# A wait on GpSimd for the landing of its last scatters, ahead of the end of its program

## What was changed

GpSimd's program gets four waits behind its last scatter: each is for one of the semaphores `put_out` at its last value. SyncE's four waits, which are for the same values, stay.

```diff
                 if n + LEAD < TILES:
                     gather(n + LEAD)
                 scatter(n)
+            for k in range(4):
+                wait(pool, put_out[k], 16 * len(range(k, TILES, 4)))
```

## The computation

```python
def reference(x, ctx_2048, w, u, router_w, gate_w, up_w, down_w):
    x = x + wkv(64, 64, 256, w, u, layernorm(x), ctx_2048)   # a scan over the 64 time steps
    h = layernorm(x)
    # ffn(h):
    logits = einsum('th,eh->te', h, router_w)
    top_vals, top_idx = top_k(logits, 2)
    weight, expert = softmax(top_vals)[:, 0], top_idx[:, 0]
    act = silu(einsum('th,eih->eti', h, gate_w)) * einsum('th,eih->eti', h, up_w)
    out_e = einsum('eti,ehi->eth', act, down_w)
    return x + out_e[expert] * weight
```

## Baseline

| | us |
|---|---|
| median of 3 runs (lowest to highest) | 248.21 (248.19 to 248.98) |
| the profiled execution, its own time | 248.3 |
| its span in the trace | 246.5 |
| TensorE busy | 187.0 |
| VectorE busy | 170.2 |
| GpSimd busy | 146.1 |
| ScalarE busy | 104.3 |

### Profiler output for the unedited kernel

One profiled execution on the slowest core, in us unless ns is written; L12 is line 12 of the kernel. 1 busy time (PEld: TensorE's weight loads), 2 busy tenths in 40 slices (PEclk: granted clock), 3 DMA queues, 4 the chain that ended last, 5 costly groups with the idle time before them and its releaser, 6 DMA issues.

```text
span 246.5 us, 3679 instructions
## 1 busy us (share of the span) xinstructions
PE 187.0 (76%) x824; PEld 127.8 (52%) x825; DVE 170.2 (69%) x487; ACT 104.3 (42%) x271; POOL 146.1 (59%) x146
## 2 busy tenths in 40 slices
PE   0334788797977979740419999999999999999940
PEld 0222356666554655620305776766776676677620
DVE  1688889999999999779842556556565565656420
ACT  2563776976959564243401332332332223233100
POOL 1183587695967864205366476776777677673340
PEclk9999997987978597855556999999999999999995
DMA  6468285519696575205013232332332333242100
GB/s 211 156 221 299 81 247 168 198 44 317 181 316 195 186 230 161 100 3 173 3 53 98 63 106 88 109 95 78 95 105 80 89 94 118 74 93 59 34 0 0
DMA packets 20677, 30.94 MB, mean 126 GB/s; under 512 B 2510, under 2 KB 14294, under 8 KB 20664
## 3 DMA queue, kind: packets, MB, share of 16 engines
q1 hardware_dynamic: 16472, 21.17, 26.4%
q0 software_dynamic: 3744, 9.39, 13.3%
q10 hardware_dynamic: 448, 0.23, 0.4%
HBM read 22.33 MB, written 9.37 MB: 129 GB/s over the span
## 4 chain that ended last, share of the span: by engine, by line
PE 45%; DVE 15%; issue 3%; DMA 1%; ACT 1%; POOLq 1%; POOL 0%; DVEq 0%; ACTq 0%
PE bank L765 21%; PE bank L785 15%; PE bank L742 4%; PE bank L776 3%; DVE sv L872 2%; DVE at_lo L1021 2%; DVE sk L872 2%; DVE yt L882 1%; DVE six L911 1%; PE bank L655 1%; DMA shared<-x_rows,get_id 1%; DVE num_hi L1017 1%; DVE row L925 1%; PE bank L670 1%; DVE row L917 1%
## 5 line engine op out<-in xcount | busy, mean ns | idle before, releaser
L765 PE MATMUL bank<-wgu,ngt 128*128 x156 | 56.7, 487 | 0.2
L442 POOL DMA_INDIRECT out<-ob,put_id x39 | 39.5, 1013 | 25.3 <-DVE ob L1070 15.8
L436 POOL DMA_INDIRECT shared<-x_rows,get_id x39 | 38.1, 978 | 17.9 <-issue 11.0
L785 PE MATMUL bank<-wdn,hht 88*128 x156 | 41.3, 387 | 0.9 <-DVE hht L1061 0.9
L1053 DVE TENSOR_TENSOR hh<-bank,sg 128x176 f32<-128x176 f32 x39 | 13.3, 342 | 35.5 <-ACT sg L620 35.5
L785 PEld LDWEIGHTS bank<-wdn,hht 88*128 88x128 f32 x156 | 28.1, 189 | 14.9 <-issue 9.6
L765 PEld LDWEIGHTS bank<-wgu,ngt 128*128 128x128 f32 x156 | 26.9, 193 | 13.1 <-issue 2.6
L620 ACT ACTIVATE sg<-bank 128x176 f32<-128x176 f32 x39 | 12.4, 318 | 46.7 <-PE bank L765 46.7
L692 PE MATMUL bank<-kc,shared 128*128 128x128 f32 x64 | 14.8, 409 | 21.2 <-ACT shared L543 21.2
L381 POOL TENSOR_TENSOR x2t<-yt,shared 128x512 f32<-128x512 f32 x15 | 18.8, 1268 | 20.1 <-DVE yt L882 20.1
L613 ACT ACTIVATE ngt<-bank 128x256 f32<-128x256 f32 x39 | 15.0, 384 | 36.7 <-PE bank L742 36.7
(11 more groups left out here) (104 smaller groups left out, 305.5 us busy)
## 6 DMA issues: line engine op xcount, KB each, us to landing
x_rows<-row SPq DMA_DIRECT2D x8, 520.0 KB, 3.7
shared<-x SPq DMA_DIRECT2D x8, 512.0 KB, 4.0
shared<-ctx_t SPq DMA_DIRECT2D x8, 512.0 KB, 6.5
shared<-x_t SPq DMA_DIRECT2D x8, 512.0 KB, 4.9
wgu<-gate_up_t SPq DMA_DIRECT2D x8, 352.0 KB, 7.1
wdn<-down_t SPq DMA_DIRECT2D x8, 176.0 KB
shared<-x_rows,get_id POOLq DMA_INDIRECT x39
out<-ob,put_id POOLq DMA_INDIRECT x39, 2.5
```

The lines of the kernel that those rows point to most:

```text
L436: pool.indirect_dma_start(out=xg[:, n, :], out_offset=None, in_=scratch, in_offset=bass.IndirectOffsetOnAxis(ap=get_id[:, n:n + 1], axis=0 ...
L442: pool.indirect_dma_start(out=out, out_offset=bass.IndirectOffsetOnAxis(ap=put_id[:, n:n + 1], axis=0), in_=ob[n % 4][:, :], in_offset=Non ...
L765: last = nc.tensor.matmul(gu_ps[k % 2][:, 0:2 * I], ngt[k][:, g, :], wgu_flat[:, g, bass.ds(at, 2 * I)], start=(g == 0), stop=(g == G - 1))
L785: last = nc.tensor.matmul(o_ps[k % 2][:, 0:C], hht[k][:, a, :], wdn_flat[:, a, bass.ds(at, C)], start=(a == 0), stop=(a == 1))
```

## Timing with the edit

The kernel now needs 0.56% more time.

With the waits the kernel took 249.61 us (median of 22 runs) against 248.25 us before in the same series. The ratio is 1.0056, 95% interval 1.0034 to 1.0077: 1.4 us slower (0.8 to 1.9 us).

The account below looks back on a forecast made before the run. GpSimd's closing drain was taken to set the end; starting it at 241.15 instead of 239.80 us gave 248.21 + 1.35 = 249.6 us, a little less for overlap with the landing: 249.4 us, range 243.1 to 249.9 us.

Parts of the forecast that it names:

- what sets the end: Behind the last scatter, GpSimd's drain of 7.66 us ends at 246.26 us while SyncE sits 5.2 us at the closing barrier.
- the job starts when the drain is reached: At GpSimd's closing drain: its work begins once reached with GpSimd free, now 241.15 instead of 239.80 us; slower, chance 0.41.
- term of 1.35 us: At the program's end: the drain's start moves from 239.80 to 241.15 us, and the end with it, 1.35 us later.
- some overlap with the landing: At GpSimd's closing drain: part of its work overlaps the landing, lowering the sum of 249.6 us to 249.4 us.
- three cases: For GpSimd's closing drain: later end, 249.4 us (0.41); same time, about 248.2 us (0.25); faster end, about 243.2 us (0.34).
- no data moved in most of the 6.46 us: Between the last scatter's end and the drain's end: the trace's lack of data movement speaks for the drain's own job.
- second case: GpSimd's drain itself first waits for the landing, then works 5.1 us; time stays at about 248.2 us, chance 0.25.
- a job of fixed length: GpSimd's closing drain does work of fixed length, filling the 6.46 us from 239.80 to 246.26 us, that moves with its start.
- long only because a scatter is in flight: With everything landed, GpSimd's closing drain is as short as VectorE's 0.52 us; end at about 243.2 us, chance 0.34.

## Looking back

### Why the prediction was right in its time, and what its theory lacked

**The main cause.** GpSimd's drain, the instruction that closes its program at the end of the block, takes about 0.083 us for each indirect DMA that GpSimd has issued since the drain before. Here these are 39 gathers and 39 scatters: 6.44 us. Before the change this work began as soon as the last scatter's instruction was over and ran while that scatter was still on its way, so that it hid the landing, the moment at which the scatter's semaphore says that its rows have arrived (drain's end 6.46 us behind the end of the scatter's instruction). The wait puts the landing ahead of the work: drain's end 7.88 us behind the scatter's end. The tail grew by 1.42 us and the kernel by 1.4 us (0.8 to 1.9 us).

| indirect DMAs since the drain before | kernel | drain's own time, us | us for each |
|---|---|---|---|
| 78 | before, behind the scatter's end | 6.46 | 0.083 |
| 78 | with the change, all landed | 6.44 | 0.083 |
| 72 | extra drain behind the 33rd scatter | 5.97 | 0.083 |
| 39 | extra drain behind the 16th scatter | 3.3 | 0.08 |
| 39 | the last drain of that kernel | 3.2 | 0.08 |
| 6 | the change with the extra drain behind the 33rd scatter, last drain | 0.54 | 0.09 |
| 0 | gathers and scatters replaced by plain DMAs of whole tiles on SyncE | 0.02 | |

The drain's own time is its end less the end of the instruction of GpSimd that its record still holds; drains' starts are read to 0.1 us.

**Right: what sets the end.** The prediction said that behind the last scatter only GpSimd's drain counts, as SyncE has seen the landing 5.2 us before the barrier. With the change but without the drain the kernel took 244.12 us, and SyncE waited 0.2 us at the barrier.

**Right: the job starts when the drain is reached.** The prediction took the 6.46 us between the scatter's end and the drain's end as a job that moves with the drain, worth 1.35 us, and gave 249.4 us. The median is 249.61 us. Four waits of the same kind on values that had long been reached left the kernel at 248.08 us (ratio 0.9985, 0.9958 to 1.0013): the delay costs, not the waits. The term of 1.35 us measured 1.42 us.

**Slightly off: some overlap with the landing.** It took 0.2 us off the sum of 249.6 us for that. There is none left: behind the landing the drain still took 6.44 us.

**In part luck.** The range of 243.1 to 249.9 us took in all three cases that the prediction saw, and slower had a chance of only 0.41. Its one argument for the job of the drain's own, that no data moved in most of the 6.46 us, holds just as well for its second case, a drain that waits for the landing first and then works. The trace before did not tell these two apart; the drain's 6.44 us behind the landing did.

**Wrong: a job of fixed length.** The prediction called it that. One more drain behind the 33rd scatter, where GpSimd has time, made the last drain end with the landing, 1.4 us behind the last scatter, and the kernel took 242.76 us (ratio 0.9745, 0.9699 to 0.9792). A drain behind the 16th of the 39 scatters, with half of the indirect DMAs issued, split the job into 3.3 and 3.2 us. The length goes with the number of indirect DMAs, so the length in one trace held for the change only because the change left that number alone.

**The rivals.** That the drain first waits for the landing and then works 5.1 us, which would have left the time at 248.2 us, is refuted: it took 6.44 us behind the landing. A drain does wait for a scatter in flight, but beside its work: with 6 indirect DMAs left it ended 1.4 us behind the last scatter's end, with the landing, and took 0.54 us where all had landed. That it is long only because a scatter is in flight, which would have given 243.2 us, is refuted by the 6.44 us as well. (By the prediction's own terms this case comes to 243.6 us: a drain of 0.52 us from 241.15 us ends 4.6 us before 246.26 us.) A time near 243 us was to be had, but by doing the drain's work sooner or leaving the drain out.

The Trainium skill (VectorE: DVE Perf Modes, section "The DRAIN you can't avoid") puts the drains that the runtime adds before and behind a kernel at a constant of about 12 ns on all engines. The drain here is the block's own, as it is gone when the block leaves it out, and that figure must not be taken for it: it took 7.66 us before and 6.44 us after.

What the drain does with each DMA is not shown. The Trainium skill (DMA: Bandwidth & Descriptors, section "SWDGE vs HWDGE vs iDMA") says that the descriptors of DMAs that GpSimd issues are made by software on GpSimd itself. The traces list these DMAs under a queue named software_dynamic, which agrees, but no run here shows that work. That the drain keeps books on the descriptors there would fit, but is only argued. Gathers and scatters cost it about the same: 23 gathers and 16 scatters took 3.3 us, 16 gathers and 23 scatters 3.2 us. It does not go by the bytes moved, as three of the 6 scatters that took 0.54 us moved next to nothing (0.00 MB). Whether it goes by DMAs or by the rows that they list stays open, as all of them list 128 rows.

### What to carry to other kernels

When an engine's closing drain sets the end, ask what it works on and whether that work runs beside the last transfer: a wait ahead of it turns two things that ran side by side into a chain, even if another engine already waits for the same semaphore. In a kernel with many indirect DMAs on GpSimd, read the record of its closing drain, less the work of GpSimd that the record holds. If it is long, move the drain's work: one more drain where GpSimd has slack brought this kernel from 248.24 to 242.76 us, and leaving the drain out, with the landing waited for, brought 244.12 us. The intervals of the two overlap (ratios 0.9699 to 0.9792 and 0.9783 to 0.985), so that neither is shown to be the better.

### What was not expected of the hardware

- GpSimd's drain takes about 0.083 us for each indirect DMA since the drain before: 6.44 us for 78, 3.2 us for 39, 0.54 us for 6. A scatter in flight did not hold this work up (6.46 us for 78 with the last scatter in flight), but the drain did not end before it had landed (with 6 left, 1.4 us behind the end of the scatter's instruction).
- A drain in the middle is cheap where GpSimd can catch up: with the 5.97 us behind the 33rd scatter GpSimd sat 6.77 us before the next scatter instead of about 1.6 us, and the scatters then followed each other every 1.3 us instead of every 2.6 us, until they were back in step before the last.
- A drain's record begins before the work ahead of it is over: the one of 5.14 us without indirect DMAs held 5.04 us of vector work and next to nothing of its own.
